# Decoder layer on one core: another setup order, and two small matmuls widened to 128 partitions

## The edit

- VectorE writes the convolution diagonals first after the parameters land, and the memsets and constants that were ahead of them come behind; the memset of `decay` stands behind two small ones.
- TensorE spreads the tap rows first, and the two matmuls of the output bias come behind them. The first X stage waits for one half of the tap weights at a time, and the other setup results are awaited at the start of F.
- ScalarE loads the Silu table in the setup and the Exp table in iteration 0, by activations on a spare column, and iteration 0 has its own order of ScalarE instructions. All other iterations keep their order.
- The split of W1 stands in the setup and no longer at the start of stage S.
- The step matmul and the second-bias matmul contract over 128 partitions where they contracted over 8. The other rows of their weights are zero (`b2_pad` is made from used columns of `w_in`; `w_dt_rows` has its first rows cleared).

```
-        SETUP_DVE = 14
+        SETUP_DVE = 18
 (tensor)
+            pe.wait_ge(diag_done, HALVES * NCONV)
+            pe.wait_ge(setup["dve"], 2)
+            for h in range(HALVES):
+                pe.matmul(spread_ps[h][:], ones[:].to_broadcast([P, P]), probs[:, 0, h * TOK:(h + 1) * TOK],
+                          start=True, stop=True).then_inc(spread_done, 1)
             pe.wait_ge(par_in, 16)
-            pe.wait_ge(setup["dve"], 2)
             pe.matmul(f_ps[:, 0:D], pc("bv").to_broadcast([P, P]), pc("wo"), start=True, stop=False)
             pe.matmul(f_ps[:, 0:D], ones_row, pc("bo_row", rows=1), start=False, stop=True)\
                 .then_inc(setup["pe"], 1)
-            (the spread stood here, then) pe.wait_ge(setup["act"], 2)
...
-                    mm = pe.matmul(y_ps[:, t * P:(t + 1) * P], comb_t[:, t * P:(t + 1) * P],
-                                   pc("b2_rows", rows=NEXP), start=True, stop=True)
+                    mm = pe.matmul(y_ps[:, t * P:(t + 1) * P], x1t[:, t * P:(t + 1) * P],
+                                   b2_pad, start=True, stop=True)
...
+                    if isinstance(it, int) and it == START["X"]:
+                        pe.wait_ge(taps_done, h + 1)
...
-                pe.matmul(f_ps[:], pc("w_dt_rows", h * P, (h + 1) * P, DTR, 96),
-                          dt_low, start=True, stop=True).then_inc(f_filled, 1)
+                pe.matmul(f_ps[:], pc("w_dt_rows", h * P, (h + 1) * P),
+                          att_cols, start=True, stop=True).then_inc(f_filled, 1)
...
+                if isinstance(it, int) and it == START["F"]:
+                    pe.wait_ge(setup["act"], 2)
+                    pe.wait_ge(setup["dve"], SETUP_DVE - 2)
...
-            pe.wait_ge(setup["dve"], SETUP_DVE - 2)
-            pe.wait_ge(taps_done, HALVES)
             run(pe, iteration)
 (scalar)
+            act.activation(warm[:], ones[:], ACT.Silu).then_inc(setup["act"], 1)
...
+            def load_exp_table():
+                act.wait_ge(setup["act"], 3)
+                act.activation(warm[:], ones[:], ACT.Exp).then_inc(setup["act"], 1)
...
+                if isinstance(it, int) and it == 0:
+                    if F is not None:
+                        low_copy(F)
+                        load_exp_table()
+                        softplus_part(F, p, 0, 0)
+                        softplus_part(F, p, 0, 1)
+                        softplus_exp(F, p, 0)
+                        softplus_part(F, p, 1, 0)
+                        softplus_part(F, p, 1, 1)
+                        softplus_exp(F, p, 1)
+                        softplus_ln(F, p, 0)
+                        softplus_ln(F, p, 1)
+                        step_decay(F, p, 0, 0)
+                        step_decay(F, p, 0, 1)
+                        skip_term(F, A, p, 0)
+                    if X is not None:
+                        x_copy(X, 1 - p, 0)
+                    if F is not None:
+                        skip_term(F, A, p, 1)
+                        (step_decay of states 1 and 2)
+                    if X is not None:
+                        x_copy(X, 1 - p, 1)
+                        x_silu(X, 1 - p, 0)
+                        x_silu(X, 1 - p, 1)
+                else: (the order of before)
 (vector)
-            dve.memset(decay[:], 0.0).then_inc(setup["dve"], 1)
             dve.memset(ones_row, 1.0).then_inc(setup["dve"], 1)
             dve.memset(ones[:], 1.0).then_inc(setup["dve"], 1)
-            dve.memset(vv[:], 0.0).then_inc(setup["dve"], 1)
+            dve.memset(decay[:], 0.0).then_inc(setup["dve"], 1)
+            dve.memset(att[:], 0.0).then_inc(setup["dve"], 1)
             dve.wait_ge(par_in, 16)
             (the eight diagonals; then select_r, bc, memset of vv, kbias, which stood ahead of them)
...
+            dve.wait_ge(taps_done, HALVES)
+            dve.memset(b2_pad, 0.0).then_inc(setup["dve"], 1)
+            dve.wait_ge(setup["dve"], SETUP_DVE - 4)
+            dve.tensor_copy(b2_pad[0:NEXP], pc("b2_rows", rows=NEXP)).then_inc(setup["dve"], 1)
+            dve.wait_ge(setup["dve"], SETUP_DVE - 3)
+            dve.wait_ge(setup["pe"], 1)
+            dve.memset(pc("w_dt_rows", rows=NEXP), 0.0).then_inc(setup["dve"], 1)
+            (the body of split_w1, whose call at the start of stage S is gone)
```

More of the change, by code:

```diff
@@ L136, in decoder_layer @@
         att_cols = att[:].rearrange("p t d -> p (t d)")
-        comb_t, low, c_part, dt_low = x1t[0:NEXP], att_cols[64:104], att_cols[80:96], att_cols[96:96 + DTR]
+        comb_t, low, c_part = x1t[0:NEXP], att_cols[64:104], att_cols[80:96]
         ones_row = x2t[0:1, 0:P]
@@ L144, in decoder_layer @@
         ident, neg_a = pc("ident"), pc("a_log")
+        b2_pad = pc("w_in", P, 2 * P)
         comb = pc("w_in", 0, 2 * NT * NEXP).rearrange("p (q t e) -> p q t e", q=2, t=NT)
@@ L233, in a_bank @@
             return a_ps[bank(name)]
+        spread_ps = [a_bank("x0"), a_ps[1 - bank("x0")]]
         def wait_bank_read(eng, it, name):
@@ L373, in _ @@
                 .then_inc(setup["pe"], 1)
[L374 to L379, removed]
             def hidden(it, c, u):
@@ L817, in _ @@
             act.activation(bo[:], f_ps[:, 0:D], ACT.Copy).then_inc(setup["act"], 1)
-            act.wait_ge(setup["dve"], SETUP_DVE - 2)
+            act.activation(warm[:], ones[:], ACT.Silu).then_inc(setup["act"], 1)
+            act.wait_ge(setup["dve"], SETUP_DVE - 5)
             def per_seq(ap):
@@ L958, in iteration @@
                     act.wait_ge(setup["dve"], SETUP_DVE)
[L959 to L1088, removed]
@@ L1102, in iteration @@
-                if A is not None:
-                    exp_probs(A, 2)
-                if M is not None:
-                    gelu(M, 15)
-                if S is not None:
-                    step_decay(S, 1 - p, 13, 1)
-                    step_decay(S, 1 - p, 14, 0)
-                    z_copy(S, 0)
-                if A is not None:
-                    pt_copy(A, 2, 0)
-                    pt_copy(A, 2, 1)
-                    exp_probs(A, 3)
-                if S is not None:
-                    z_copy(S, 1)
@@ L1116, in iteration @@
-                if F is not None:
-                    softplus_ln(F, p, 0)
-                    softplus_ln(F, p, 1)
-                if M is not None:
-                    gelu(M, 16)
-                    gelu(M, 17)
-                if O is not None:
-                    ln_scale(O, 2, acc[:, p], 3)
-                if A is not None:
-                    pt_copy(A, 3, 0)
-                if S is not None:
-                    step_decay(S, 1 - p, 14, 1)
-                if A is not None:
-                    pt_copy(A, 3, 1)
@@ L1130, in iteration @@
-                if S is not None:
-                    step_decay(S, 1 - p, 15, 0)
-                if M is not None:
-                    gelu(M, 18)
-                if F is not None:
-                    skip_term(F, A, p, 0)
-                if X is not None:
-                    x_copy(X, 1 - p, 0)
-                if M is not None:
-                    gelu(M, 19)
-                    gelu(M, 20)
-                    gelu(M, 21)
-                if F is not None:
-                    skip_term(F, A, p, 1)
@@ L1144, in iteration @@
-                if M is not None:
-                    gelu(M, 22)
-                    gelu(M, 23)
-                if S is not None:
-                    step_decay(S, 1 - p, 15, 1)
-                if A is not None:
-                    att_copy(A)
-                if F is not None:
-                    step_decay(F, p, 0, 0)
-                    step_decay(F, p, 0, 1)
-                    step_decay(F, p, 1, 0)
-                    step_decay(F, p, 1, 1)
-                    step_decay(F, p, 2, 0)
-                    step_decay(F, p, 2, 1)
@@ L1158, in iteration @@
-                if X is not None:
-                    x_silu(X, 1 - p, 0)
-                    x_copy(X, 1 - p, 1)
-                if S is not None:
-                    z_silu(S, 0)
-                    z_silu(S, 1)
-                if X is not None:
-                    x_silu(X, 1 - p, 1)
+                if isinstance(it, int) and it == 0:
[17 more added lines that the diff above has]
+                        skip_term(F, A, p, 1)
+                        step_decay(F, p, 1, 0)
+                        step_decay(F, p, 1, 1)
+                        step_decay(F, p, 2, 0)
+                        step_decay(F, p, 2, 1)
+                    if X is not None:
+                        x_copy(X, 1 - p, 1)
+                        x_silu(X, 1 - p, 0)
+                        x_silu(X, 1 - p, 1)
+                else:
+                    if M is not None:
+                        ln_scale(M, 1, x2, 0)
+                        ln_scale(M, 1, x2, 1)
+                        ln_scale(M, 1, x2, 2)
+                        ln_scale(M, 1, x2, 3)
+                    if O is not None:
+                        gelu(O, 24)
```

(232 more changed lines are left out.)

13 lines of the change are left out of this document (removed).

## What the kernel has to compute

```
xz = einsum('bld,ed->ble', x, W_in);  x_in, z = split(xz)         # 256 + 256
x_conv = silu(conv_b + sum_k shift(x_in, k) * conv_w[:, k])       # 4 taps
dt_lo, Bm, Cm = split(x_conv @ W_xp.T, [8, 24])
dt = softplus(dt_lo @ W_dt.T + b_dt);  A = -exp(A_log)            # 16 states
h  = exp(dt * A) * h + dt * Bm * x_conv ;  y = sum_n h * Cm       # scan over 64 steps
x  = layernorm(x + (y + x_conv * D) * silu(z) @ W_out.T)
x  = layernorm(x + attention(x, ctx, 16 heads of 8))
h  = gelu(x @ fc1_w[e].T + fc1_b[e]);  y = h @ fc2_w[e].T + fc2_b[e]
x  = layernorm(x + sum_e combine[e] * y)                          # top 2 of 8 experts
```

## Where the time went without the edit

| | before |
|---|---|
| median of 3 runs | 1769.87 us (1767.46 to 1773.14) |
| the profiled execution: time, span | 1774.29 us, 1772.5 us |
| PE (TensorE) busy | 1613.0 us, 91% |
| ACT (ScalarE) busy | 1509.6 us, 85% |
| DVE (VectorE) busy | 1497.4 us, 84% |
| POOL (GpSimd) busy | 1345.9 us, 76% |
| second-bias matmul, line 408, 8x128 by 8*128, 128 times | median 270 ns each |
| expert matmul, line 399, 128x128 by 128*128, 4096 times | mean 277 ns each |
| step matmul, line 569, 8x512 by 8*128, 64 records | median 692 ns each |
| table loads of ACT | 1.28 us each |

### Its profile

How to read it: one execution, slowest core, us unless ns; L and a number is a source line. 1 busy time by engine, 2 the same in 40 slices (tenths; PEclk the granted TensorE clock), 3 DMA queues, 4 the chain that set the end, 5 groups by cost and what they waited for, 6 DMA issues and landing times.

```text
span 1772.5 us, 32087 instructions
## 1 busy us (share of the span) xinstructions
PE 1613.0 (91%) x11432; PEld 1209.0 (68%) x11432; DVE 1497.4 (84%) x2280; ACT 1509.6 (85%) x2311; POOL 1345.9 (76%) x743
## 2 busy tenths in 40 slices
PE   6347689999999999999999999999999999999997
PEld 2114357777777777777777777777777777777876
DVE  3988999898989999898979999899989999994321
ACT  4555679999999999999989999999999998987652
POOL 0899979797978979796968979697878979793000
PEclk8566889999999999999999999999999999999999
DMA  4111112121211212121112112121112112110000
GB/s 166 46 56 60 54 49 61 43 61 49 63 35 61 61 49 66 44 61 50 61 37 62 60 48 68 37 66 36 58 55 61 60 44 60 49 55 1 7 1 13
DMA packets 47194, 91.88 MB, mean 52 GB/s; under 512 B 5424, under 2 KB 5424, under 8 KB 46768
## 3 DMA queue, kind: packets, MB, share of 16 engines
q1 hardware_dynamic: 47024, 89.66, 16.2%
HBM read 84.92 MB, written 4.72 MB: 51 GB/s over the span
## 4 chain that ended last, share of the span: by engine, by line
ACT 31%; PE 30%; DVE 16%; issue 14%; POOL 8%; ACTq 0%; DVEq 0%; POOLq 0%
PE y_ps L399 10%; ACT hid L838 5%; ACT decay L829 5%; DVE state L1312 5%; DVE in_ps L1305 4%; POOL state L1504 4%; ACT L838 4%; ACT L829 4%; PE a_ps L424 3%; POOL ysum L1513 3%; DVE du L1355 3%; PE h_ps L389 3%; PE a_ps L546 2%; PE h_ps L391 2%; ACT x L844 2%
## 5 line engine op out<-in xcount | busy, mean ns | idle before, releaser
L1504 POOL TENSOR_TENSOR state<-state,c_all 128x1024 f32<-128x1024 f32 x256 | 628.9, 2462 | 188.6 <-DVE state L1312 186.7
L1513 POOL TENSOR_TENSOR ysum<-ysum,state 128x1024 f32<-128x1024 f32 x256 | 615.7, 2405 | 21.7 <-POOL state L1504 0.9
L1312 DVE TENSOR_TENSOR_SCAN state<-decay,in_ps 128x1024 f32<-128x1024 f32 x256 | 584.1, 2282 | 30.6 <-ACT decay L829 10.4
L399 PEld LDWEIGHTS y_ps<-w2s,hid 128*128 128x128 f32 x4096 | 491.2, 192 | 59.6 <-issue 36.6
L399 PE MATMUL y_ps<-w2s,hid 128*128 128x128 f32 x4096 | 515.8, 277 | 8.9 <-DVE acc L1288 8.1
L829 ACT ACTIVATE decay<-dt,par 128x504 f32<-128x504 f32 x512 | 336.4, 705 | 26.4 <-DVE state L1312 25.1
L1305 DVE TENSOR_TENSOR in_ps<-b_ps,du 128x1024 f32<-128x1024 f32 x256 | 313.2, 1224 | 36.7 <-PE b_ps L577 33.7
L838 ACT ACTIVATE hid<-h_ps,par 128x512 f32<-128x512 f32 x256 | 176.9, 691 | 79.1 <-PE h_ps L391 77.6
L577 PE MATMUL b_ps<-bc,select_r 128*128 128x512 f32 x256 | 145.3, 568 | 67.1 <-DVE in_ps L1305 59.4
L838 ACT ACTIVATE hid<-f_ps,par 128x512 f32<-128x512 f32 x256 | 177.0, 691 | 7.0 <-PE f_ps L391 6.2
L1288 DVE SCALAR_TENSOR_TENSOR acc<-y_ps,par,acc 128x128 f32<-128x128 f32 x448 | 124.5, 340 | 63.3 <-PE y_ps L399 63.3
(11 more groups left out here) (130 smaller groups left out, 2644.0 us busy)
## 6 DMA issues: line engine op xcount, KB each, us to landing
c_all<-c_rows SPq DMA_DIRECT2D x256, 256.0 KB, 3.2
xt<-x_t SPq DMA_DIRECT2D x16, 256.0 KB, 3.5
ctxs<-ctx_t SPq DMA_DIRECT2D x16, 256.0 KB, 4.0
xtok<-x_tok SPq DMA_DIRECT2D x16, 256.0 KB, 4.2
out<-acc SPq DMA_DIRECT2D x16, 256.0 KB, 3.4
hid<-w SPq DMA_DIRECT2D x1, 2048.0 KB, 9.8
w2s<-w SPq DMA_DIRECT2D x1, 2048.0 KB, 14.2
par<-params SPq DMA_DIRECT2D x1, 1005.5 KB, 5.0
```

Source lines behind the costliest of these rows:

```text
L399: mm = pe.matmul(y_ps[:, t * P:(t + 1) * P], hid[:, u % HID_RING, t * P:(t + 1) * P], w2s[:, u * D:(u + 1) * D], start=j == 0, stop=j == H ...
L1312: dve.tensor_tensor_scan(state_of(S, n).rearrange("p h t -> p (h t)"), decay[:, n % DECAY_RING].rearrange("p h t -> p (h t)"), in_ps[:].re ...
L1504: pool.tensor_tensor(h, h, c_all[:, n % C_RING, :].unsqueeze(1).to_broadcast([P, HALVES, TOK]), ALU.mult).then_inc(prod_done, 1)
L1513: pool.tensor_tensor(ysum[:, q], ysum[:, q], state_of(S, n), ALU.add).then_inc(add_done, 1)
```

## Timing with the edit

The kernel now needs 0.67% less time.

The changed kernel took 1758.38 us (median of 6 runs, 1756.47 to 1759.41) and the kernel before 1770.26 us (median of 6, 1766.43 to 1773.14): a ratio of 0.9933, 95% interval 0.9918 to 0.9948, or 11.9 us by the medians. Its profiled execution had a span of 1756.4 us. ScalarE and GpSimd are busy as long as before (ACT 1510.0 us, POOL 1346.4), and VectorE 6.6 us longer (1504.0), so on these three engines it is waiting time that fell. TensorE's busy time fell by 12.3 us (1613.0 to 1600.7). Of this the first tap stage is 2.2 us; the record of a matmul is longer at the lower clock, and no run ties the rest to the time of the kernel.

The account below looks back on a forecast made before the run. The start's single chain, then scans on POOL and VectorE, were taken as the bound. VectorE would be ready 10.1 us earlier, but the broadcast of B limits this to 8.7: 1769.9 - 8.7 = 1761.2 us, range 1755.5 to 1766.

Parts of the forecast that it names:

- The start is one chain, and an earlier first scan shifts all that follows: Setup and first chunk's X and F stages: single chain until 47.41 us; scans bound the stretch behind, so iterations shift too.
- The W1 split costs nothing in the setup: VectorE ahead of first scan input: 2.29 + 4.42 us; data lands near 13 us, VectorE then idles until about 26.
- The Exp table and the first exp give back 1.9 us: ScalarE's softplus in iteration 0: Exp table loaded ahead hides 1.28 us, the first exp 0.6 us.
- The tap stage gains 1.5 us: TensorE setup: diagonals and spread start about 1.5 us earlier; bias matmuls add 1.6, a 0.98 us gap goes, shorter matmuls sooner.
- The broadcast of B moves only by the tap stage's 1.5 us and then ends last: Behind ten tap matmuls: its end moves from 40.18 to 38.7 us, where the first scan input starts, 8.7 us earlier.
- The wide matmuls change nothing: Step and second-bias matmuls: 8 rows take 270 ns where the full expert matmul takes 277, so no gain.
- the 10.1 us that VectorE gained: Ahead of first scan input: VectorE ready 6.7 + 1.5 + 1.9 = 10.1 us earlier.
- Later iterations could lose more than the start gains: PE-bound later iterations: lower clock or worse table-load interleaving, about 1776 us; chance 0.04 for slower by over 0.3%.

## Review

### Why the prediction was right, and which terms were mis-sized

The prediction gave 1761.2 us, 8.7 less than before, in a range of 1755.5 to 1766; measured were 1758.38 us, 11.9 less. The main cause is that the first scan started 12.16 us earlier (36.62 us instead of 48.78) and that the scans' stretch behind it took as long as before. Farther back the total is less exact: the last chunk's gate product (VectorE's product with silu(z), once a chunk) came 16.0 us earlier in one trace of the changed kernel and 20.1 us in the other, and over the six comparisons that were run the fall of the median and the move of the first scan differ by up to 3.6 us. So the parts below are read off the first scan and not off the total. They add up to 12.3 us:

- The tap stage and its projection ended 3.67 us earlier: ScalarE copied the first low rows (dt_lo, B and C) at 21.80 us instead of 25.47.
- Moving the W1 split into the setup was worth 5.5 us. With it alone the first scan moved by 7.8 us, 2.3 of which had been gained ahead of the split's place, and the kernel took 0.995 of the time.
- ScalarE's preloaded tables and new order in iteration 0 were worth 3.08 us. Without them the first scan came at 41.88 us instead of 38.80 and the median was 1763.60 us instead of 1759.54, in two kernels whose low rows were copied at the same moment (24.11 and 24.14 us) and which otherwise differ in TensorE's setup order alone.

Point by point:

- "The start is one chain, and an earlier first scan shifts all that follows" held. VectorE was busy 65.41 and 65.49 us in the 73 us behind the first scan, POOL 67.35 and 67.51, and the first chunk's gate product moved by 12.1 us. The second chunk's moved by 13.8 us, mainly because sixteen attention matmuls ran at a granted clock of 1.00 in 1.95 us where they had run at 0.50 in 3.42; no term of the forecast has that.
- "The W1 split costs nothing in the setup" held: it ran from 12.65 to 19.3 us, and VectorE's next work came at 22.5 us.
- "The Exp table and the first exp give back 1.9 us" held for `du`, VectorE's product of step size and x_conv that the scan input needs: with the ScalarE part undone the first scan input was 2.0 us later. The forecast did not use a second effect, as it had the decay ready in time: without the new order the decay comes 1.24 us after the scan input and holds the scan.
- "The tap stage gains 1.5 us" is the step that failed, by its size: it gained 3.67 us. The stage started 1.48 us earlier (13.67 to 12.19) and was also 2.18 us shorter (9.16 to 6.98 us for the same sixteen records). The forecast had these shorter matmuls come sooner because a pause of TensorE was gone, and took too little for it. The reason did not hold either: with the pause kept the stage took 6.95 us in one trace, and without it 9.17 us in another.
- "The broadcast of B moves only by the tap stage's 1.5 us and then ends last" was mis-sized with that term and by 1.39 us of its own. It was the last to end (35.12 us, `du` at 35.01), but it had moved by 5.06 us: 3.67 of the tap stage and 1.39 behind it, mainly as the ten tap matmuls ahead of it took 5.97 us instead of 6.98, with less of that at the lower clock. From the low rows' copy to the broadcast's end it took 14.7 us in the three traces of the kernel before, with or without its W1 split moved, and 12.9 to 13.3 us in the five of the changed kernel and its variants, whether ScalarE's part, TensorE's order or the wide rows were undone, so which part of the change gives the 1.39 us stays open. With the forecast of 38.7 us for its end it would have hidden 1.4 of the 10.1 us that VectorE gained; in fact it hid 0.1.
- "The wide matmuls change nothing" was read off the second-bias matmul and held for it (270 and 275 ns). The step matmul's record fell from 692 to 595 ns. With both matmuls back at 8 rows the ratio was 0.9942 (0.9923 to 0.9961), so no effect on the total can be told from none.
- "Later iterations could lose more than the start gains", the forecast's way to 1776 us, did not come: every chunk's gate product was at least 12.1 us earlier.

How much of the 2.18 us is the change's and how much is luck the runs do not show. In both traces of the changed kernel, and in that of it with 8 rows, the taps' matmuls were fast from the start of the stage, by about 12 us, and it took 6.98 us. With the same TensorE instructions, but ScalarE's part undone, the stage took 9.17 us and they became fast at 16.7 us. With TensorE's old order and its pause, the stage took 9.16, 8.81 and 6.95 us in three traces of kernels that had run the same TensorE instructions up to there, and 9.37 us in a fourth with the rest of the change. So neither the order nor the pause sets that moment alone. The Trainium skill ("TensorE: Matmul & The Clock Gate", Part 1) says that the number of slow matmuls at a start varies between runs of the same kernel; the 8.81 to 9.16 us against 6.95 here agree with it. Whether the new order also shifts its mean can't be said: the low rows' copy came at 25.47, 25.12 and 23.18 us with the old setup, at 21.80, 21.39, 24.11 and 21.12 us with the new one, and at 24.14 us with the new one but TensorE's old order.

### What to carry to other kernels

At the start of a pipelined kernel, look for work that an engine does in the chain although its data came long before, and move it to where that engine idles: 6.7 us of VectorE work was worth 5.5 us alone, and the rest became visible only once the next to end (here ScalarE's decay, by 1.24 us) was moved as well. List all that the first critical instruction waits for, with the time at which each is ready, and work out for every part of the change how it moves each of these times. Give any forecast over TensorE's first microseconds a margin of some 2 us, and compare experiments at equal times of a common milestone before you read a difference.

### What the runs showed of the hardware

- TensorE's first large matmuls (the setup's and the taps') changed from 0.85 to 0.42 us apart at a moment that differed between executions: at 18.0 us and between 17.2 and 17.7 us in two of the kernel before, at 12.2 us or before and at about 10.5 us in two of the changed kernel, at 16.7 us in the kernel without ScalarE's part. The profile gives a granted clock of 1.00 for both sides of it (7.30 to 11.10 us and 12.20 to 19.20 us of the changed kernel), so in these first microseconds the clock column does not show it and the distances do. From 26.5 us on it does. The windows of the changed kernel, of TensorE alone (busy time, granted clock, DMA share, GB/s), show 0.50, the 1.2 GHz level, through 6.1 us of unbroken work behind a gap, and then 0.99, the 2.4 GHz level:

```profile
7.30:11.10 3.80, 3.77 (x5) 1.00 0.97 418
...
12.20:19.20 7.00, 7.00 (x18) 1.00 0.70 297
...
26.50:32.60 6.10, 6.10 (x8) 0.50 0.33 120
32.60:38.00 5.40, 5.25 (x14) 0.99 0.00 0
```

- The loop makes five passes of two iterations. At each of its four turns back TensorE stands 1.66 to 2.10 us with nothing that the profile names, in all eight traces. What it waits for there stays open. What follows differs: behind 14 of these 32 pauses the granted clock fell to 0.50 for some microseconds, and the next two gate products were 100.0 to 100.5 us apart; behind the other 18 it stayed at 1.00, and they were 98.7 to 98.8 us apart. The kernel before shows both, first two of the pauses and then TensorE alone behind each (busy time, granted clock, DMA share, GB/s):

```profile
714.47 0.49 PE L577 MATMUL b_ps<-bc,select_r 128*128 128x512 f32 x1 [1.82 <-issue]
...
914.33 0.49 PE L577 MATMUL b_ps<-bc,select_r 128*128 128x512 f32 x1 [2.09 <-issue]
```

```profile
715.60:719.30 3.70, 3.70 (x19) 1.00 0.00 0
915.50:919.20 3.70, 3.70 (x11) 0.54 0.02 4
```

  The length of the pause does not decide it (1.77 to 2.10 us with a fall, 1.66 to 2.04 without), and the same kernel has another number of falls in another execution: 2 and 1 in the kernel before, 1 and 0 in the changed kernel. This is one part of why two spans of one kernel differ by some microseconds (1756.4 and 1752.2 us in the changed kernel), more than most parts of this change are worth.
- A table load takes 1.28 us, and the activation behind it starts at once (the load at 30.55 us, the Ln at 31.84). The Trainium skill ("ScalarE: Activation LUTs", "What ACT_TABLE_LOAD costs") gives 1283 ns for the load itself, and the trace agrees. It adds a drain of about 1380 ns to each switch, and there the trace differs: the Exp ahead of that load ended at 30.54 us, so the switch cost the 1.28 us alone. No load stands at a line with Copy, Identity, Relu or Abs in these traces.
